# A graph network on one core: SyncE fetches part of one batch of rows, row by row, in place of GpSimd's gathers

### What does this kernel compute?

```python
# x (50000, 128), src and dst (25000,), e (25000, 4, 1), edge_attr (25000, 70)
def layer0(x, src, tgt, edge_attr):
    ni, nj = x[src], x[tgt]
    mask = edge_attr[:, 0:1] < 8
    f = elu(concat([ni, nj, ni - nj, edge_attr[:, :65]]) @ Wf + bf) * mask
    a = tanh((ni @ Wq) * (f @ Wk) * scale @ Wa)
    s = exp(a) / exp(segment_sum(a, src))[src]
    return (x + segment_sum(s * f, src)) @ Wu + bu

def layer1(h, e, src, dst):
    src2, dst2 = concat([src, dst]), concat([dst, src])
    e2 = concat([e, e]); e2 = e2 / segment_sum(e2, dst2)[dst2]     # 0 where src == dst
    f = lambda y: segment_sum(y[src2] * e2, dst2)
    k1 = f(x); k2 = f(x + k1 / 3); k3 = f(x + (k2 - k1 / 3)); k4 = f(x + (k1 - k2 + k3))
    return x + 0.125 * (k1 + 3 * (k2 + k3) + k4)

x = layernorm(x + layer0(...)); out = layernorm(x + layer1(x, e, src, dst))
```

### What does the change do?

Batch 48 of 49 (number 47 from 0, `SPB`) gets a buffer of its own, `gs_s`. In the sorted pass SyncE fetches its first 4 columns, in the first hop the first 4 and in the last hop all 8, and GpSimd leaves these out. SyncE loads four indices into registers from SBUF and starts four DMAs of one row each; the 512 or 1024 rows are spread over the batches 0 to 42 of the stage, behind SyncE's other work of each batch: 3, 3 and about 6 groups of four a batch. The engines that read the batch wait for a semaphore of these rows too. SyncE now waits at the start of hops 0, 2 and 3 for the store that completes its source. Two semaphores of the first pass are folded into others (left out below), and `gs[b % NG]` becomes `gt(b)` wherever it is read.

```diff
@@ -736,6 +735,30 @@
         stage = ctx.enter_context(ExitStack())
         NG = 5
         gs = [sb(f"gs{i}", [128, B, W], F32, stage) for i in range(NG)]
+        SPB = NB - 2
+        gs_s = sb("gs_s", [128, B, W], F32, stage)
+        own_rows_in = sem("s_rows_in")
+        rows_in = {i: sem(f"h_rows_in{i}") for i in (0, 3)}
+        SP_COLS = [4, 0, 0, 8]
+
+        def gt(b):
+            return gs_s if b == SPB else gs[b % NG]
+
+        def share_of(units, b):
+            span = SPB - 4
+            return range(b * units // span, (b + 1) * units // span) if b < span else range(0)
+
+        def wait_gs(e, b):
+            e.wait_ge(x_in[b % NG], rows_landed(b))
+            if b == SPB:
+                e.wait_ge(own_rows_in, 128 * 4 * 16)
+
+        def fetch(sp, regs, index, c0, n, to, table, done):
+            p, c = n // 2 if len(to) == 8 else n, (n % 2 if len(to) == 8 else 0) * 4
+            sp.load(regs, index[p:p + 1, c0 + c:c0 + c + 4])
+            for i in range(4):
+                row = sp.snap(regs[i], min_val=0, max_val=table.shape[0] - 1)
+                sp.dma_start(to[c + i][p:p + 1, :], table[bass.DynSlice(row, 1), :]).then_inc(done, 16)
         da = [sb(f"da{i}", [128, B, D + 1], F32, stage) for i in range(3)]
         xa_t = [sb(f"rows_t{i}", [128, B * 128], F32, stage) for i in range(2)]
         a_run = sb("a_run", [128, C], F32, stage)
@@ -751,7 +774,7 @@
         tail_junk = sb("tail_junk", [128, H, C], F32, stage)
 
         def rows_landed(b):
-            return (len(range(b % NG, NS, NPT)) * Q * 2 + times(b, NG) * B) * 16
+            return (len(range(b % NG, NS, NPT)) * Q * 2 + times(b, NG) * B - (4 if b == SPB else 0)) * 16
 
         def da_stored(b):
             return put_count(b % 3) + times(b, 3) * 16
@@ -776,7 +799,7 @@
         def z_view(b):
             return z_psum[b % 2].rearrange("p (f j) -> p f j", j=B)
 
-        def own_sync(sp):
+        def own_sync(sp, regs):
             for b in range(NB + 2):
                 if b < NB:
                     sp.wait_ge(s_da, b + 1)
@@ -785,14 +808,16 @@
                     k = b - 2
                     sp.wait_ge(s_normed, k + 1)
                     sp.dma_start(sorted_rows(x1s, k), normed[k % 3][:, :, :]).then_inc(x1_out[k % 3], 16)
+                for n in share_of(128, b):
+                    fetch(sp, regs, edge_id, SPB * B, n, [gs_s[:, j, :] for j in range(4)], rows_e, own_rows_in)
 
         def own_gpsimd(g):
             for b in range(NB):
                 if b >= NG:
                     g.wait_ge(s_res, b - NG + 1)
-                for j in range(B):
+                for j in range(4 if b == SPB else 0, B):
                     c = b * B + j
-                    g.indirect_dma_start(gs[b % NG][:, j, :], None, rows_e[:, :], bass.IndirectOffsetOnAxis(
+                    g.indirect_dma_start(gt(b)[:, j, :], None, rows_e[:, :], bass.IndirectOffsetOnAxis(
                         ap=edge_id[:, c:c + 1], axis=0)).then_inc(x_in[b % NG], 16)
             for i in range(3):
                 g.wait_ge(put_out[(NB - 1 - i) % 3], da_stored(NB - 1 - i))
...
+                wait_gs(pe, b)
...
-                    t = pe.matmul(o, gs[b % NG][:, j, FX:FX + D], ident[:, :], start=False, stop=True)
+                    t = pe.matmul(o, gt(b)[:, j, FX:FX + D], ident[:, :], start=False, stop=True)
...
@@ -1208,6 +1233,8 @@
                                      normed[k % 3][:, j, :], None, bounds_check=N - 1, oob_is_err=False
                                      ).then_inc(put_rows[k % 3], 16)
 
+        gx_s = gs_s[:, :, :].rearrange("p j f -> p (j f)")[:, 0:B * D]
+
         PIECES = [(b, 0, B) for b in range(NB - 1)] + [(NB - 1, 0, B // 2), (NB - 1, B // 2, B)]
         NPC = len(PIECES)
         RUNS = 2 * NPC - 1
@@ -1258,13 +1285,34 @@
 
             def landed(b):
 
-                n = (slot(b, 4, h) + 1) * B * 16
+                n = slot(b, 4, h) + 1
+                n = n * B * 16
+                if b % 4 == SPB % 4:
+                    n -= sum(SP_COLS[:h + (b == SPB)]) * 16
                 return n - (h + (b == NB - 1)) * B // 2 * 16 if b % 4 == (NB - 1) % 4 else n
 
-            def gxv(i):
-                return gx[i].rearrange("p (j f) -> p j f", j=B)
-
-            def hop_sync(sp):
+            def wait_rows(v, b):
+                v.wait_ge(g_in[b % 4], landed(b))
+                if b == SPB and SP_COLS[h]:
+                    v.wait_ge(rows_in[h], 128 * SP_COLS[h] * 16)
+
+            def gxt(b):
+                return gx_s if b == SPB else gx[b % 4]
+
+            def gxv(b):
+                return gxt(b).rearrange("p (j f) -> p j f", j=B)
+
+            def fetch_share(sp, regs, b):
+                cols = [gx_s[:, j * D:(j + 1) * D] for j in range(SP_COLS[h])]
+                for n in share_of(128 * SP_COLS[h] // 4, b):
+                    fetch(sp, regs, far_row, SPB * B, n, cols, source, rows_in[h])
+
+            def hop_sync(sp, regs):
+                if h == 0:
+                    sp.wait_ge(far_row_set, 1)
+                    sp.wait_ge(f_out, 16)
+                elif h > 1:
+                    sp.wait_ge(x_out, h * 16)
                 if h == 1:
                     sp.wait_ge(x_out, 16)
                 elif h:
@@ -1308,6 +1356,7 @@
                         if h and k == NB - 1:
                             total_out(k - 1)
                             total_out(k)
+                    fetch_share(sp, regs, b)
 
             def hop_gpsimd(g):
                 if h == 0:
@@ -1319,9 +1368,9 @@
                 for b in range(NB):
                     if b >= 4:
                         g.wait_ge(z_set, done + b - 3)
-                    for j in range(B):
+                    for j in range(SP_COLS[h] if b == SPB else 0, B):
                         c = b * B + j
-                        g.indirect_dma_start(gx[b % 4][:, j * D:(j + 1) * D], None, source[:, :],
+                        g.indirect_dma_start(gxt(b)[:, j * D:(j + 1) * D], None, source[:, :],
                                              bass.IndirectOffsetOnAxis(ap=far_row[:, c:c + 1], axis=0)
                                              ).then_inc(g_part if C - B <= c < C - B // 2 else g_in[b % 4], 16)
                     if h == 3 and b >= 4:
@@ -1436,7 +1485,7 @@
                         else:
                             v.wait_ge(us_set, done + b)
                     return v.tensor_tensor(zf.rearrange("p (h f) j -> p j h f", h=H),
-                                           by_head(gxv(b % 4)[:, c0:c1, 0:D]),
+                                           by_head(gxv(b)[:, c0:c1, 0:D]),
                                            per_head(wt_rest[:, c0:c1, :] if b == NB - 1 else wt[:, b * B + c0:b * B + c1, :]), ALU.mult)
 
                 def go_on(i):
@@ -1468,7 +1517,7 @@
                                            per_head(inv[:, b * B + c0:b * B + c1, :]), ALU.mult)
 
                 for b in range(NB - 1):
-                    v.wait_ge(g_in[b % 4], landed(b))
+                    wait_rows(v, b)
                     weigh(b).then_inc(z_set, 1)
                     if h and b >= 1:
                         add_total(b - 1, 0)
@@ -1565,10 +1614,11 @@
         with nc.Block() as block:
             @block.sync
             def _(sp):
-                own_sync(sp)
+                regs = [sp.alloc_register(f"row{i}") for i in range(4)]
+                own_sync(sp, regs)
                 d_load(sp, 0)
                 for hop_of in hops:
-                    hop_of[0](sp)
+                    hop_of[0](sp, regs)
 
             @block.gpsimd
             def _(g):
```

More of the change, by code:

```diff
@@ L185, in build @@
         tmp1 = sb("tmp1", [128, 1], F32, held)
-        iota_done, idx_a, idx_b, idx_c, idx_zero, ends_in, w_in, u_in, e_sb_in, pad_out = (sem(n) for n in (
-            "iota_done", "idx_a", "idx_b", "idx_c", "idx_zero", "ends_in", "w_in", "u_in", "e_sb_in", "pad_out"))
+        iota_done, idx_a, idx_b, idx_c, idx_zero, ends_in, w_in, e_sb_in = (sem(n) for n in (
+            "iota_done", "idx_a", "idx_b", "idx_c", "idx_zero", "ends_in", "w_in", "e_sb_in"))
         pt0_zero, zero_set, neg_w_set = sem("pt0_zero"), sem("zero_set"), sem("a_neg_w_set")
@@ L253, in _ @@
                     sp.dma_start(idx[LP0:LASTP, d, NS - 1, :], rest[LP0:LASTP]).then_inc(idx_c, 16)
-                sp.dma_start(rows_e[2 * E:2 * E + 8, :], zero[:, :]).then_inc(pad_out, 16)
+                sp.dma_start(rows_e[2 * E:2 * E + 8, :], zero[:, :]).then_inc(far_out, 16)
                 for s in range(NS):
@@ L267, in _ @@
                     if s == 10:
-                        sp.dma_start(wu[:, :], Wu[:, :]).then_inc(u_in, 16)
+                        sp.dma_start(wu[:, :], Wu[:, :]).then_inc(w_in, 16)
                         for i in range(B):
                             sp.dma_start(bu8[:, i, :], bu.rearrange("(o n) -> o n", o=1).to_broadcast([128, D])
-                                         ).then_inc(u_in, 16)
```

(24 more changed lines are left out.)

### What does the profiler show before the change?

The page is one execution under the profiler, slowest core; times in us unless marked ns, Lnnn a source line. Parts: engine busy times, 40 slices in busy tenths (PEclk is TensorE's granted clock), DMA queues, the critical chain, the costliest instruction groups (busy, mean ns, idle before and its releaser), DMA issues.

```text
span 4462.8 us, 28403 instructions
## 1 busy us (share of the span) xinstructions
PE 1305.9 (29%) x6274; PEld 1055.7 (24%) x6274; DVE 2328.3 (52%) x5707; ACT 1439.2 (32%) x3235; POOL 2652.5 (59%) x2760
## 2 busy tenths in 40 slices
PE   3555654466666122221222221223210000000000
PEld 3555544454455122211122220122200000000000
DVE  5446432455556655545466665566665444444442
ACT  2333334455555122222233332233322222222221
POOL 5455554555554656654666665566646676677776
PEclk7666667788888555555555555555555555555555
DMA  3343356454444333333566665566653333333332
GB/s 86 110 124 124 124 120 148 129 159 148 154 153 145 95 114 119 118 108 115 170 201 202 203 205 165 173 201 213 203 204 125 108 109 99 104 109 109 109 109 67
DMA packets 275251, 622.37 MB, mean 139 GB/s; under 512 B 100370, under 2 KB 143525, under 8 KB 268830
## 3 DMA queue, kind: packets, MB, share of 16 engines
q1 hardware_dynamic: 179496, 421.87, 27.5%
q0 software_dynamic: 94672, 198.33, 16.6%
q10 hardware_dynamic: 912, 0.36, 0.0%
HBM read 318.98 MB, written 310.84 MB: 141 GB/s over the span
## 4 chain that ended last, share of the span: by engine, by line
another core or an unknown queue 30%; DVE 17%; issue 15%; POOL 9%; ACT 7%; PE 3%; DMA 1%; POOLq 0%; DVEq 0%; ACTq 0%
POOL gs L1324 5%; DVE psum L1457 4%; POOL out_dram L1207 4%; DVE da L1467 2%; PE psum L817 2%; DVE stats L929 1%; DVE tn L1422 1%; DVE psum L1438 1%; DVE new_res L925 1%; ACT psum L1393 1%; DVE psum L954 1%; ACT goes_on L1376 1%; ACT d_normed L1128 1%; DVE d_stats L1150 1%
## 5 line engine op out<-in xcount | busy, mean ns | idle before, releaser
L1324 POOL DMA_INDIRECT gs<-u,far_row x1176 | 1120.7, 953 | 555.2 <-issue 369.9
L1097 PE MATMUL psum<-bu,first_row 128*128 128x384 f32 (+1 forms) x262 | 213.7, 919 | 1294.8 <-DVE d_res L1145 948.4
L321 POOL DMA_INDIRECT pt<-in_x_dram,idx x392 | 380.0, 969 | 331.4 <-DMA rows_e<-pt 216.5
L795 POOL DMA_INDIRECT gs<-rows_e,edge_id x392 | 370.5, 945 | 337.1 <-DVE new_res L925 193.8
L1393 ACT ACTIVATE psum<-da 128x512 f32<-128x512 f32 x288 | 172.9, 600 | 1165.4 <-DVE tn L1422 420.3
L1207 POOL DMA_INDIRECT out_dram<-normed,out_idx x392 | 397.1, 1013 | 218.0 <-issue 119.6
L1324 POOL DMA_INDIRECT gs<-x1s,far_row x392 | 371.8, 948 | 213.1 <-issue 133.6
L1457 DVE TENSOR_TENSOR_SCAN psum<-goes_on,psum 128x1024 f32<-128x1024 f32 (+1 forms) x200 | 449.2, 2246 | 14.7 <-remote 11.6
L1097 PEld LDWEIGHTS psum<-bu,first_row 128*128 128x128 f32 (+1 forms) x262 | 65.1, 309 | 1343.9 <-DVE d_res L1145 987.0
L1438 DVE TENSOR_TENSOR psum<-gs,psum 128x1024 f32<-128x1024 f32 x192 | 233.2, 1214 | 278.1 <-DMA gs<-u,far_row 239.2
L1111 ACT COPY d_xt<-psum 128x384 f32<-128x384 f32 x131 | 62.4, 476 | 939.1 <-remote 833.4
(11 more groups left out here) (237 smaller groups left out, 4403.0 us busy)
## 6 DMA issues: line engine op xcount, KB each, us to landing
u<-da SPq DMA_DIRECT2D x144, 512.0 KB
rows_e<-pt SPq DMA_DIRECT2D x48, 1056.0 KB
total<-tn SPq DMA_DIRECT2D x98, 512.0 KB
gs<-total SPq DMA_DIRECT2D x98, 512.0 KB
da_d<-da SPq DMA_DIRECT2D x49, 516.0 KB
x1s<-normed SPq DMA_DIRECT2D x49, 512.0 KB
gs<-u SPq DMA_DIRECT2D x49, 512.0 KB
gs<-x1s SPq DMA_DIRECT2D x49, 512.0 KB
```

Source lines behind the costliest of these rows:

```text
L321: g.indirect_dma_start(pt[i][:, j, r, FX:FX + D], None, x[:, :], bass.IndirectOffsetOnAxis(ap=idx[:, r, s, j:j + 1], axis=0)).then_inc(x_i ...
L795: g.indirect_dma_start(gs[b % NG][:, j, :], None, rows_e[:, :], bass.IndirectOffsetOnAxis(ap=edge_id[:, c:c + 1], axis=0)).then_inc(x_in[b ...
L1097: pe.matmul(d_new_psum[0:P, 0:RR * D], first_row[:, 0:P], bu8[:, 0:RR, :].rearrange("p r f -> p (r f)"), start=True, stop=False)
L1324: g.indirect_dma_start(gx[b % 4][:, j * D:(j + 1) * D], None, source[:, :], bass.IndirectOffsetOnAxis(ap=far_row[:, c:c + 1], axis=0)).the ...
```

### How fast was the old version?

| | |
|---|---|
| median of 3 runs | 4426.33 us (4422.37 to 4438.11) |
| the profiled execution | 4464.6 us, its span 4462.8 us |
| GpSimd (POOL) busy | 2652.5 us, 59% of the span |
| VectorE (DVE) busy | 2328.3 us, 52% |
| ScalarE (ACT) busy | 1439.2 us, 32% |
| TensorE (PE) busy | 1305.9 us, 29% |
| gathers of the sorted pass, L795 | 392, of 945 ns in the mean |
| gathers of the first hop, L1324 from `x1s` | 392, of 948 ns |
| gathers of hops 1 to 3, L1324 from `u` | 1176, of 953 ns |
| scatters of the last hop, L1207 | 392, of 1013 ns |

### Faster or slower?

The kernel now needs 8.7% more time.

The kernel with the change takes 4813.02 us (4797.67 to 4832.06, 8 runs) where the kernel before takes 4427.14 us on the same chip: a ratio of 1.087, 95% interval 1.0846 to 1.0894, so 386 us slower. Its profiled execution has a span of 4795.9 us, 333 us more than the span before.

| stage | before, us | after, us | difference |
|---|---|---|---|
| up to the sorted pass | 748 | 739 | -9 |
| sorted pass | 722 | 676 | -46 |
| first hop | 620 | 739 | +119 |
| second and third hop (no rows by SyncE) | 1246 | 1229 | -17 |
| last hop | 1127 | 1413 | +286 |

The account below looks back on a forecast made before the run. The last hop was taken as bound by GpSimd, 20.2 us a batch, with SyncE's rows fitting beside it. Gains of 0 to 2, 0 to 2 and 0 to 6 us, about 6, gave 4421 us, 4400 to 4475 in 8 of 10 cases.

Parts of the forecast that it names:

- SyncE's cost of a row: All three stages: 0.5 to 0.7 us a row with its index load share, 12 to 17 us a last-hop batch.
- that number: End of last hop: ScalarE stands still 25.32 us, GpSimd waits 13.76 us for normalized rows; 0 to 6 us gained.
- The rival that was named: Last hop: row about 1 us, 24 us a batch, SyncE's loads set pace; 4550 us; over 0.5% slower, chance 0.24.
- the gathers taken away lie off the path: All three stages: 16 gathers leave GpSimd, at most 20 us (0.45%) won directly, little of it on the path.
- The terms of the expected gain: Sorted pass 0 to 2 us, first hop 0 to 2, last hop 0 to 6; sum given as about 6 us.
- A step that missed the other way: Sorted pass: last batch's gathers wait 9.47 us for VectorE's buffer, so four fewer before it gain only 0 to 2 us.

### Why was the prediction wrong?

The forecast was 4421 us, most likely within 0.5% of the kernel before; measured were 4813.02 us against 4427.14, 8.7% slower.

**The main cause.** SyncE's own time for the rows became longer than a batch, and the plain loads that it starts stand behind the rows in its order. With the rows of the last hop left to GpSimd the kernel took 99 us more than before instead of 386, so the last hop's rows cost 287 us; with those of the first hop taken out too it was 26 us faster than before, so the first hop's cost 125 us. In the last hop VectorE waited 741.7 us for loads of totals, and TensorE waited 440.7 us for loads of dense rows, nearly all in the first hop, where it was 1.6 us before.

**The step that failed: SyncE's cost of a row.** The prediction put it at 0.5 to 0.7 us, 12 to 17 us for the 24 rows of a batch, and held that this fits beside GpSimd's 20.2 us with little room. In fast stretches that is what a row costs: 14.53 us for 24. But the next group took 40.98 us and the one before 42.03, as most of SyncE's instructions then took 0.7 us, down to a register operation of otherwise 0.044 us, with another 0.7 us from one to the next. Over two groups a row took (42.03 + 14.53) / 48 = 1.18 us, and a batch 28 us and the plain DMAs. The estimate was taken from one instruction, the start of a plain DMA at 0.43 us, and the range had no room for slow stretches.

The Trainium skill, "DMA: Bandwidth & Descriptors", section "Latency and other measured facts", puts the floor of a `tensor_load`, which is here the load of four indices, at about 600 ns. The trace agrees: 0.563 us in the median, 0.14 us for each of the four rows. That price was within the estimate; the slow stretches are what was not.

**Why the stretches are slow, as far as shown.** They depend on GpSimd's indirect DMAs. In the kernel with the change one slow stretch began some 12 us into a run of 32 of them and was over within about 4 us of its end. With the last hop's scatters left out GpSimd's runs were 8 long, and each full group of 24 rows looked at took 13.2 to 13.9 us. With the plain loads moved to ScalarE's queue, SyncE did nothing but the rows: they took 2.32 us each while GpSimd worked in runs of 56 to 80, and 0.58 us each after all the other engines had stopped. The scatters are not needed for it, as the first hop has none and was slowed as well. The trace of the kernel before may have held a sign of it: ScalarE stood still 25.32 us ahead of the end, inside a run of GpSimd, with no releaser that the profile could name. That this has the same cause was not shown. The prediction used that number for what it did to GpSimd's scatters and did not ask whether an engine that has 78 instructions a batch to get through could be held up in the same way. Which path of the chip SyncE and GpSimd contend for stays open, and so does how long a run and how short a break it takes: in the sorted pass, with runs of 8 and breaks of 3.2 us, rows already took 0.6 to 1.1 us, group by group.

**The rival that was named, and its size.** The prediction's other side was a row at 1 us, batches some 3 us longer and 4550 us. Its mechanism is what happened, SyncE's order of work setting the pace; its price was too low. A row took 1.18 us instead of 1, and batches of the last hop came 29.4 us apart instead of 22.1 (by VectorE's first instruction of each, batches 2 to 42), so 7.3 us more. It also looked at the last hop alone. The first hop, where the prediction counted 6 to 8 us for the 12 rows of a batch, lost 125 us. Its groups of 12 rows took 6.2 to 6.9 and about 20 us in turn, with GpSimd in runs of 16 gathers, and the loads of dense rows stood behind them. Below are nine rows at the end of a slow group with the load behind them, and then the next two groups:

```profile
1591.69 14.46 SPq L761 DMA_DIRECT2D gs_s<-x1s  x9
...
1606.21 0.43 SPq L1100 DMA_DIRECT2D d_x<-in_x_dram  x1
...
1608.36 6.29 SPq L761 DMA_DIRECT2D gs_s<-x1s  x12
...
1608.88 0.90 PE L1118 MATMUL psum<-ident,d_x 128*128 128x128 f32 x3 [14.98 <-DMA d_x<-in_x_dram]
...
1616.88 19.62 SPq L761 DMA_DIRECT2D gs_s<-x1s  x12
```

**Two limits and not one.** Moving the last hop's plain loads to ScalarE's queue brought the batches back to 22.7 us apart, and yet the kernel took 4825.08 us: when VectorE came to SyncE's batch, more than half of its rows were still to be fetched, and it waited 343.40 us for them. So another order of SyncE's work would not have been enough. At the 2.32 us that a row then cost, 1024 rows need some 2400 us (an estimate from the two figures), twice the last hop's 1127 us. In the kernel with the change the price was lower, 1.18 us, while its batches were held back and GpSimd stood still for some 18 to 20 us after every 32 DMAs, so that the delay itself seems to have given SyncE its fast stretches; that reading was not tried apart. The Trainium skill, "DMA: Bandwidth & Descriptors", section "Issuing engines are not separate DMA queues", says that starting DMAs from several engines saves only the sequencer's time to start them, usually small beside the transfer. The first half agrees: the loads' wait went away with it. In this case that time was not small: it was the main cost of the rows.

**Instructions, not transfers.** With 1024 row DMAs at fixed addresses, one instruction a row in place of 3.25, the last hop took 1153 us, 26 us over the kernel before, in place of 1413. The DMAs themselves are therefore not the main cost.

**The steps that held.** The claim that the gathers taken away lie off the path in the sorted pass was right: with one plain DMA in their place and no row work the kernel took 4391.67 us, against 4391.39 us before (ratio 0.9983 to 1.002). For the first and the last hop the same claim was not tried by itself. The terms of the expected gain, 0 to 2, 0 to 2 and 0 to 6 us, have their middle at 5 us, not at the 6 us that the prediction names; 4421 us is what 5 us give.

**A step that missed the other way.** For the sorted pass 0 to 2 us were expected. With rows there alone the whole kernel was 26 us faster (ratio 0.992 to 0.9963). That gain isn't the four gathers', as the kernel with one plain DMA in their place shows. It comes with SyncE's row work, under which GpSimd gathers mostly in runs of 8 with a break of about 3.2 us, and not in runs of 8 and 16 in turn with breaks of 3 and 9 us. That the shorter runs are the reason was not tried apart from the row work.

### What carries over to other kernels?

Before work is given to an engine that looks idle, add up its time, not by one fast instruction but with room for stretches in which each is far dearer, and compare it with the batch; then ask which loads stand behind that work in its order, and by when the work itself must be done. Per-row DMAs with addresses from registers are paid in instructions: here 0.58 us a row while the other engines stood still, 1.18 us in the kernel with the change and 2.32 us beside engines at full pace, where one indirect DMA of 128 rows took GpSimd 1.24 us. A price measured in a kernel that is being held back can be too low for the kernel in which the hold is gone. And time each stage of such a change by itself: one of the three here gained 0.6% while the other two lost 9%.

### What did the runs show of the hardware?

- SyncE's instructions were fast in some stretches and slow in others. A register operation took 0.044 us in the median and 0.7 us in slow stretches, and a row 0.54 us against 3.4 us. In the last hop the slow stretches came inside GpSimd's unbroken runs of indirect DMAs, 32 of them in the one shown, and were absent in the stretch looked at when the runs were 8 long with breaks of 5.5 us. In the sorted pass of the kernel with the change, at runs of 8 with breaks of 3.2 us, 12 rows took 6.7 to 13.7 us (from the third batch on), which is mostly between the two speeds.
- With nothing else for SyncE to do, 445 rows took 1034 us while GpSimd worked in runs of 56 to 80 indirect DMAs, and 558 rows 324 us after every other engine had stopped.
- GpSimd itself does not slow in such stretches: its gathers took 0.944 us in the median before and 0.947 after.
- Reading four indices from SBUF into registers took 0.563 us in the median, and 1.6 us at most.
